# Subtracting the softmax maxima in four 32-row tiles, for two heads and two steps at once

### What does this kernel compute?

```python
qk = (x @ W_qk + b_qk).reshape(b, s, H, D_HEAD, 2)
q, k = (qk[..., 0], qk[..., 1])
v = (x @ W_v + b_v).reshape(b, s, H, D_HEAD)
sim = jnp.einsum('bihd,bjhd->bhij', q, k) * D_HEAD ** (-0.5)
attn = jax.nn.softmax(sim, axis=-1)
o = jnp.einsum('bhij,bjhd->bihd', attn, v)
```

### What was edited?

From unit 1 on the subtraction is the first product of a group instead of the last of each step. It is one round of four matmuls on tiles of 32 rows: head 0 for steps j and j + 1, head 1 for steps j and j + 1. `minus` and `m_rows` therefore have their live row in each of four quarters, and the maxima are copied four times instead of two. The product begins the accumulation in both score buffers, so it waits for the exponential of the step before. The last of the three score products now closes it. Unit 0 keeps the old order.

```diff
         def m_at(n):
 
-            return 0 if n < 1 else (n + 1) // 2 * 32
+            return 0 if n < 1 else (n + 1) // 2 * 64
...
-                for head in range(2):
-                    sp.dma_start(m_rows[n % 2][head * DH:head * DH + 1, :].rearrange("o (t n) -> o t n", n=P).bitcast(F32),
+                for i in range(4):
+                    head = i // 2
+                    sp.dma_start(m_rows[n % 2][i * QT:i * QT + 1, :].rearrange("o (t n) -> o t n", n=P).bitcast(F32),
                                  mT[n % 2][head * IT:(head + 1) * IT, :].bitcast(F32)).then_inc(m_landed[n % 2], 16)
...
-            for head in range(2):
-                G.memset(minus[head * DH:head * DH + 1, :].bitcast(F32), -1.0).then_inc(minus_made, 1)
-            wait(pool, minus_made, 2)
+            for i in range(4):
+                G.memset(minus[i * QT:i * QT + 1, :].bitcast(F32), -1.0).then_inc(minus_made, 1)
+            wait(pool, minus_made, 4)
...
+            def less_maxima(j):
+
+                n, t = divmod(j, JT)
+                wait(pe, exp_done, j)
+                if t == 0:
+                    wait(pe, m_landed[n % 2], m_at(n))
+                for i in range(4):
+                    at = slice(i * QT, (i + 1) * QT)
+                    T.matmul(scores(j + i % 2)[:, i // 2, :], minus[at, :], m_rows[n % 2][at, :], start=True, stop=False)
+
             def columns(j):
...
-                        T.matmul(banks[:, head, :], k_part[at, pair, keys], q_part[at, pair, toks], start=(i == 0), stop=False)
+                        mm = T.matmul(banks[:, head, :], k_part[at, pair, keys], q_part[at, pair, toks], start=(i == 0 and n == 0), stop=(i == 2 and n > 0))
+                if n > 0:
+                    mm.then_inc(cols_mm, 1)
+                    return
                 if j == 0:
                     for made in first_m_made:
                         wait(pe, made, 1)
-                    wait(pe, minus_made, 2)
-                elif t == 0:
-                    wait(pe, m_landed[n % 2], m_at(n))
+                    wait(pe, minus_made, 4)
...
                 j = 2 * g
+                if n > 0:
+                    less_maxima(j)
                 if 0 < g and j + LEAD < STEPS:
                     rows(j + LEAD)
                 columns(j)
```

### Where does the old version spend its time?

The page is one execution under the profiler, slowest core; times in us unless marked ns, Lnnn a source line. Parts: engine busy times, 40 slices in busy tenths (PEclk is TensorE's granted clock), DMA queues, the critical chain, the costliest instruction groups (busy, mean ns, idle before and its releaser), DMA issues.

```text
span 220.6 us, 3476 instructions; the slowest of 8 cores (219.4 to 220.6 us)
## 1 busy us (share of the span) xinstructions
PE 211.6 (96%) x1230; PEld 113.6 (52%) x1230; DVE 155.3 (70%) x353; ACT 102.7 (47%) x147; POOL 161.2 (73%) x90
## 2 busy tenths in 40 slices
PE   7999998999999999999999999899999999999992
PEld 3575565555555554555445545454554435446642
DVE  0887877586586678557845978586767399178995
ACT  2575676544653645445435434453464336334210
POOL 4144726589689979887989799979989999992020
PEclk9999999999999999999999999999999999999997
DMA  5640000000001001000100010001000000000101
GB/s 132 161 93 4 0 0 0 3 1 1 0 18 33 0 1 39 13 0 0 39 13 0 5 46 2 0 12 41 0 3 25 25 0 3 0 0 1 51 0 48
DMA packets 6801, 4.48 MB, mean 20 GB/s; under 512 B 2760, under 2 KB 6272, under 8 KB 6784
## 3 DMA queue, kind: packets, MB, share of 16 engines
q1 hardware_dynamic: 6064, 4.12, 7.1%
q10 hardware_dynamic: 720, 0.14, 0.3%
HBM read 2.13 MB, written 0.52 MB: 12 GB/s over the span
## 4 chain that ended last, share of the span: by engine, by line
PE 84%; DVE 10%; issue 2%; ACT 2%; POOL 1%; DVEq 0%; POOLq 0%; ACTq 0%
PE psum L1223 25%; PE psum L1204 20%; PE psum L1176 10%; PE psum L1213 6%; PE psum L1324 3%; PE psum L1246 3%; PE psum L1131 3%; PE psum L1138 2%; PE psum L1235 2%; PE psum L1132 1%; PE psum L1329 1%; DVE mx L835 1%; DVE rightb L808 1%; DVE w_stage L887 1%; PE psum L1148 1%
## 5 line engine op out<-in xcount | busy, mean ns | idle before, releaser
L479 POOL TENSOR_TENSOR prob_sum<-prob_sum,probs 128x1024 f32<-128x1024 f32 x46 | 110.0, 2391 | 18.9 <-ACT probs L577 15.1
L835 DVE TENSOR_REDUCE mx<-psum 128x2 f32<-128x1024 f32 x64 | 78.0, 1224 | 34.9 <-PE psum L1176 34.8
L577 ACT ACTIVATE probs<-psum 128x1024 f32<-128x1024 f32 x64 | 63.1, 1024 | 61.6 <-PE psum L1213 61.5
L1223 PE MATMUL psum<-probs,v 128*64 128x512 f32 x256 | 62.2, 605 | 0.0
L1223 PEld LDWEIGHTS psum<-probs,v 128*64 128x64 f32 x256 | 15.4, 136 | 30.6 <-issue 24.4
L1176 PE MATMUL psum<-k_hi,q_hi 64*128 64x512 f32 x128 | 29.0, 450 | 0.9 <-DVE mx L835 0.6
L1204 PE MATMUL psum<-q_hi,k_hi 64*128 64x512 f32 x128 | 25.9, 400 | 0.0
L1204 PE MATMUL psum<-q_lo,k_hi 64*128 64x512 f32 x128 | 25.4, 391 | 0.0
L1213 PE MATMUL psum<-m_rows,minus 64*128 64x512 f32 x128 | 25.3, 388 | 0.0
L1204 PE MATMUL psum<-q_hi,k_lo 64*128 64x512 f32 x128 | 25.3, 388 | 0.0
L1176 PEld LDWEIGHTS psum<-k_hi,q_hi 64*128 64x128 f32 x128 | 12.0, 183 | 17.8 <-issue 13.6
(11 more groups left out here) (230 smaller groups left out, 251.7 us busy)
## 6 DMA issues: line engine op xcount, KB each, us to landing
rden<-den_inv SPq DMA_DIRECT2D x48, 32.0 KB, 1.9
x_sb<-in_x SPq DMA_DIRECT2D x2, 256.0 KB, 4.8
wmod_sb<-in_wmod SPq DMA_DIRECT2D x1, 256.0 KB, 2.8
w_stage<-in_w_v SPq DMA_DIRECT2D x1, 256.0 KB, 3.1
wo_sb<-in_w_out SPq DMA_DIRECT2D x1, 256.0 KB, 3.7
out<-x2b SPq DMA_DIRECT2D x2, 128.0 KB, 1.8
out<-w_stage SPq DMA_DIRECT2D x2, 128.0 KB, 1.9
m_rows<-mT SPq DMA_DIRECT2D x14, 2.0 KB
```

The lines of the kernel that those rows point to most:

```text
L479: G.tensor_tensor(total, so_far, probs[(n * JT + t) % RING][:], ALU.add).then_inc(summed, 1)
L577: A.activation(probs[j % RING][:], scores(j).rearrange("p k n -> p (k n)"), ACT.Exp, scale=SCALE).then_inc(exp_done, 1)
L835: V.tensor_reduce(mx2[:, i % 2, :, i // 2], rows_banks(r), AX, ALU.max).then_inc(rows_max, 1)
L1223: mm = T.matmul(ps_o[head * DH:(head + 1) * DH, :], v[:, t, h * DH:(h + 1) * DH], probs[j % RING][:, head * BANK:(head + 1) * BANK], start ...
```

### How long did it take before?

| | before |
|---|---|
| time, median of 3 | 223.06 us |
| profiled execution: its time | 222.37 us |
| profiled execution: span of the slowest core | 220.6 us |
| TensorE busy | 211.6 us, 96% |
| GpSimd busy | 161.2 us, 73% |
| VectorE busy | 155.3 us, 70% |
| ScalarE busy | 102.7 us, 47% |
| share of TensorE in the chain that ended last | 84% |
| subtraction of the maxima, 128 matmuls | 25.3 us busy, 388 ns each |

### What was predicted before the run?

TensorE was taken to bound the kernel from unit 1 on. Each group loses 0.46 us and pays 0.43 us, gaining 0.03 us; times 28 that is 0.8 us, giving 222.4 us, range 219.0 to 224.8 us.

### Faster or slower?

Slower: a run takes 2.3% more time than it did.

The changed kernel takes 227.98 us (median of 4 runs, 227.86 to 228.02) against 223.0 us before (median of 4 beside it). The ratio is 1.0228, with a 95% interval of 1.0214 to 1.0242: 5 us slower.

The account below looks back on a forecast made before the run.

Parts of the forecast that it names:

- TensorE's products stand back to back: From unit 1 on, TensorE bounds the kernel and every matmul is on the path, so TensorE time is summed over 28 groups.
- Four tiles of 32 rows run together: In the new round, four row tiles at once were called plausible; if so, the round streams in 0.23 us.
- The round costs a product of 0.23 us and one more change of tile shape of 0.20 us: Each group pays 0.43 us for the round and the new 32-to-64-row change, against 0.46 us for two lost subtractions.
- The new wait ahead of the group, for the exponential, hardly bites: Ahead of each group, the exponential of the step before ends in time; at most a few tenths lost over all.
- The four copies of the maxima have a whole group more than they need: Ahead of the round, the four copies of the maxima were said to have a whole group to spare; no cost counted.
- The prediction's own way to a loss: Round's four weight loads not overlapping fully: 0.1 us more each, 2 us over 28 groups, 225.1 us; slower overall given 0.30.
- the 0.8 us of the sum: Total gain forecast on TensorE: 0.03 us in each group, times 28 groups.

### Why was the prediction wrong?

The prediction said 222.4 us, a gain of 0.7 us, and the kernel took 227.98 us. Point by point:

- **TensorE's products stand back to back, so the change can be summed as TensorE time alone.** This is the step that failed. The sum held one product more, two fewer and a change of tile shape, and no term for VectorE, which reads a buffer that TensorE writes twice in a group. The subtractions that were taken away had stood between the two rows products of a group, the coarse score products of which VectorE takes the maxima. Both write the same two banks of PSUM, and VectorE reads the first out of them in between. Once the subtractions were gone the second rows product had to wait for VectorE, and the products no longer stood back to back. The prediction put this wait at nothing without looking at it.
- **Four tiles of 32 rows run together.** Right. All four are one line of 0.51 us, with 495 ns for one of them.
- **The round costs a product of 0.23 us and one more change of tile shape of 0.20 us, 0.43 us in all, for two products of 0.23 us.** Right: the next product started 0.43 to 0.44 us behind the round in all 28 groups. The Trainium skill has the rule in "TensorEngine Tiling (Array Packing)", Key Properties: changing the tiling mode drains TensorE, changing only the tile does not. The trace agrees, with 0.43 us behind the round against 0.23 us between products of one shape. The last six groups, with at most one rows product and so no second one that could wait, lost nothing and gained 0.05 us in all.
- **The new wait ahead of the group, for the exponential, hardly bites.** Right. In 27 of the 28 groups the round starts exactly as far behind the product ahead of it as the group's first product did before (0.20 to 0.56 us).
- **The four copies of the maxima have a whole group more than they need.** Wrong, though it cost little. In six of the seven units the last copy landed 0.5 to 2.1 us ahead of the round that needs it. In the other one it landed at 140.91 us, and the round waited for it:

```profile
141.05 0.51 PE L1200 MATMUL psum<-m_rows,minus 32*128 32x512 f32 x4 [0.89 <-DMA m_rows<-mT]
```

In that group the kernel before had lost 0.77 us of its own, where the second rows product waited for a maximum behind a long VectorE instruction. So the loss of the group is only a little above the others' (0.39 us against 0.23 us on average).

The main cause of the 5 us is the wait of the second rows product for VectorE. From the start of the first rows product to the start of its maximum it is 0.54 us, the maximum takes 1.23 us, and 0.05 us behind its end, 1.82 us in all, is the earliest that the second starts. The kernel before shows that there was room for this (start us, us, engine, line, operation):

```profile
111.16 0.50 PE L1176 MATMUL psum<-k_hi,q_hi 64*128 64x512 f32 x2
...
111.69 1.23 DVE L835 TENSOR_REDUCE mx<-psum 128x2 f32<-128x1024 f32 x1 [0.15 <-PE psum L1176]
...
113.34 0.40 PE L1176 MATMUL psum<-k_hi,q_hi 64*128 64x512 f32 x2
```

TensorE had 2.18 us of its own work from the one to the other (median of 22 groups), so VectorE was done 0.36 us ahead. The change took both subtractions out of that stretch and put the round in front of it. TensorE's own work there is now 1.72 us, and the distance became 1.87 us on average (1.82 us in half of the groups, 1.91 us in the others). The wait costs some 0.15 us, and the restart behind it another 0.11 us: the rows product that follows the gap is shown with 0.50 us instead of 0.39 us, and what follows it starts 0.43 us later instead of 0.32 us. Together that is 0.26 us, less the 0.03 us gained on the round: 0.23 us, in 22 groups 5.1 us.

The run that shows it left TensorE's program as changed and halved what VectorE reads for each maximum (0.69 us instead of 1.23 us): the kernel took 222.79 us. The same cut in the kernel before gave 222.35 us against 223.07 us, so there VectorE's speed mattered little (0.5 of these 0.7 us lie in one group). With the round of four tiles left out altogether the wait was still there, and the kernel took 218.29 us and not the 210 us that a cost tied to the 32-row tiles would have left. With the first rows product moved ahead of the round the wait went and a change of shape came for it: 227.30 us.

The prediction's own way to a loss was slower weight loads, 0.1 us more for each round and 225.1 us in all. None was seen: the weight loads of the round are shown with 181 ns each, against 184 ns in the kernel before.

With the wait for VectorE gone the change still doesn't give the 0.8 us of the sum. With half maxima in both kernels the changed one is 0.4 us slower (222.79 against 222.35 us; the two intervals overlap, so the totals alone don't decide). The traces say where it goes. In 21 of the 22 groups the change gains 0.02 us each, 0.4 us in all; in the one where the round waits for the copies of the maxima it loses 0.6 us (5.27 against 4.69 us); and over the last six groups it loses another 0.2 us.

### What carries over to other kernels?

Work that stands between two uses of one buffer has a second job: it hides the other engine's turnaround. Before taking it out or moving it, measure the distance between the two writes and the time from the first write to the other engine's release (here 2.18 us against 1.82 us, in half of the groups 1.91 us); only the difference is free to take. And a round in a new tile shape has to be charged with the shape change on each side that has none yet, which here took 0.20 of the 0.23 us that running four tiles at once saves in a group.

### What did the runs show of the hardware?

A short wait costs TensorE more than its length. A wait of 0.10 or 0.20 us ahead of a product pushed the next shape back by another 0.11 us (0.43 us behind the rows product instead of 0.32 us), in the changed kernel and in the one without the round alike. A first product behind a change of shape shows the same: 0.50 us instead of 0.39 us, and the next one 0.33 or 0.34 us behind it instead of 0.23 us.

Four 32-row matmuls started together and lasted 495 ns each, the same as a pair of 64-row ones behind a change of shape (0.50 us). "TensorE: Matmul & The Clock Gate" of the Trainium skill, Measured speedup vs the span model, gives 3.07 times for four row tiles of 512 columns. No run here puts such rounds back to back, so none shows that ratio; what is measured is one round at a time, at 0.43 us with its change of shape.
